# A gated-attention kernel on one core: the level of 16 tokens goes to ScalarE, and the items beside the levels get a new order

## The chip, the cores and the metric

The kernel runs on one core of a Trainium2 chip. The metric is the device time of one execution in microseconds (us). A core has TensorE (PE in the profile: matmuls, and PEld: its weight loads), VectorE (DVE), ScalarE (ACT), GpSimd (POOL) and a queue that issues DMAs (SP). Each engine works through its own instructions strictly in the order of the program, and waits on semaphores for the others.

## What is computed

```python
# attention part; x is (8 sequences, 1024 tokens, 128), 8 heads of 64
xn = layernorm(layernorm(x)) * gamma + beta
q, k, v = heads(xn @ Wq), heads(xn @ Wk), heads(xn @ Wv)
alpha = sigmoid(heads(xn @ Wa + ba))
k = k / max(norm(k), 1e-12)
def step(S, (q_t, k_t, v_t, a_t)):            # over the 1024 tokens
    S = a_t[..., None] * S + k_t[..., None] * v_t[..., None, :]
    return S, einsum('bhji,bhj->bhi', S, q_t)
x = x + layernorm(out @ Wo + residual)
# then a mixture of 8 experts (2 chosen per token) and a shared expert, again with layernorm and residual
```

## The kernel before, in words

The attention part takes 16 groups `g` of 512 tokens (`NT` = 4 tiles of 128 tokens), two groups to a sequence. Each group is done in two halves `c`; a half has two pairs `i` of heads. The decayed scores inside a tile of 128 tokens are built by doubling. At level `l` (runs of `LEVELS[l]` = 1, 2, 4, 8, 16, 32, 64 tokens) TensorE multiplies the keys with the queries (`level`, L652 to L680) into one of the two PSUM buffers `L`, and VectorE multiplies keys and queries in `Z` with the products of the gates, `TT` (`update`, L905 to L916; GpSimd makes `TT` in `gate_products`). Level `l + 1` reads that `Z`.

The scores of a level then have to be kept. Up to `BLOCKS`, so for runs of 1 to 16 tokens, VectorE does it with a masked copy of 128x512 into the compact buffer `AC` (`merge`, L918 to L939). When that is full, ScalarE copies `AC` into the score matrix `AT` in two instructions of 64x1024 (`spread`, L793 to L801). The levels of 32 and 64 tokens ScalarE copies straight from `L` into `AT`, one instruction for each block of rows (`place`, L781 to L791). `within_tiles` then multiplies `AT` with the values.

A step is `(c, l)`: two levels' worth of matmuls for `i` = 0, 1 and then, on TensorE, the items that the table `BESIDE` gives for that step. They fill the time in which VectorE updates `Z`. An item is `(kind, later, n)`, for group `g + later`: `k`, `q`, `a` and `v` are projections (three matmuls of 512 columns each, L290 to L292), `s` the sums of squares of the keys (L635), `t` and `x` transposes (L627), `l` the router's logits (L631), `r` a transpose of keys (L650), `kv` the products of keys and values (L642), `w` `within_tiles` (L698), `f` `from_states` (L713), `o` the output projection (L298).

What orders the work around the change:

- All items but `w`, `f` and `o` write one of the two PSUM banks `PJ` in turn. An item waits until the item two places ahead of it has been read (`bank_free`). The reader is ScalarE (`take`) for `k`, `q`, `a`, `x`, `t`, `l` and `r`, VectorE for `v` (`scale_values`), `s` (`key_squares`) and `kv` (`states`).
- ScalarE's program follows the same steps: at each step first `spread` (at `l == BLOCKS`) and `place` (from `BLOCKS` on), then `take` for the step's items, then whatever is fixed to the step: `apply` makes `XHAT` at (0, 2), `XH2` at (0, 3) (`fed_tiles`), `OSUM` at (1, 4), `X1` at (1, 5). The take of an `f` item copies `OB` to `OT` (L751), and the first `o` item waits for that copy.
- VectorE's program does at each step both updates, then the merge, then `states` at (0, 1) and (1, 1), `key_squares` at (0, 3) and (1, 4), `scale_values` at (0, 5), (0, 6) and (1, 0).

The mixture of experts follows the attention part in blocks of its own, which the change leaves alone.

```python
                        for b in range(0, P, 2 * sz):
                            got = bank_of(g, c, l)[b:b + sz, :, 0:2 * NT * sz].rearrange("p h (n i) -> p h n i", i=sz)
                            last = nc.scalar.activation(AT[b:b + sz, :, :, :, b + sz:b + 2 * sz].rearrange("p h j t i -> p h (j t) i"), got, ACT.Copy)
```

Of the kernel before, what the change touches and what calls it, by code (L numbers as in the profile page):

```python
# [27 lines left out]
P = 128  # L28
NT = 4
# [16 lines left out]
LEVELS = [1, 2, 4, 8, 16, 32, 64]  # L46
BLOCKS = LEVELS.index(32)
CB = 64
# [178 lines left out]
def build(nc, x, Wq, Wk, Wv, Wa, ba, Wo, gamma, beta, gate_w, w_gate, w_up, w_down, sw_gate, sw_up, sw_down,  # L227
# [4 lines left out]
    with top:  # L232
# [139 lines left out]
        with att:  # L372
# [104 lines left out]
            with nc.Block() as block:  # L477
# [58 lines left out]
                def _(v):  # L536
# [23 lines left out]
            STEPS = [(g, c, l) for g in range(NG) for c in range(2) for l in range(NL)]  # L560
# [26 lines left out]
            with nc.Block() as block:  # L587
# [3 lines left out]
                def _(pe):  # L591
# [61 lines left out]
                    def level(g, c, l, i):  # L653
# [3 lines left out]
                        else:  # L657
                            pe.wait_ge(s.up, up(g, c, l - 1, i))
                        if l >= 2:
                            pe.wait_ge(s.merged, mg(g, c, l - 2))  # L660
                        elif half(g, c):
                            pe.wait_ge(s.placed, pl(g, c - 1, l + BLOCKS))
                        for t in range(NT):
                            for b in range(0, P, CB if l < BLOCKS else 2 * sz):
                                for h in range(2):
                                    cols, n = slice(t * P + b, t * P + b + CB), (i * NT + t) * HC
                                    if l == 0:
                                        out = bank[b:b + CB, h, n:n + HC]
                                        last = nc.tensor.matmul(out, keys(p, h, cols), of_fours(p, h, 0, cols, True), start=True, stop=True)
                                    elif l == 1:  # L670
                                        out = bank[b:b + CB, h, :].rearrange("p (x n) -> p x n", x=2)[:, :, n:n + HC]
                                        last = nc.tensor.matmul(out, keys(p, h, cols), of_fours(p, h, 2, cols, False), start=True, stop=True)
                                    elif l < BLOCKS:
                                        out = bank[b:b + CB, h, n:n + HC]
                                        seconds = queries(p, h, cols).rearrange("p (m two s) -> p m two s", two=2, s=sz)[:, :, 1, :]
                                        last = nc.tensor.matmul(out, keys(p, h, cols), seconds, start=True, stop=True)  # L676
                                    else:
                                        out = bank[b:b + sz, h, (i * NT + t) * sz:(i * NT + t + 1) * sz]
                                        last = nc.tensor.matmul(out, keys(p, h, slice(t * P + b, t * P + b + sz)),  # L679
                                                                queries(p, h, slice(t * P + b + sz, t * P + b + 2 * sz)), start=True, stop=True)  # L680
# [61 lines left out]
                def _(act):  # L742
# [39 lines left out]
                    def place(g, c, l):  # L782
# [5 lines left out]
                        for b in range(0, P, 2 * sz):  # L788
                            got = bank_of(g, c, l)[b:b + sz, :, 0:2 * NT * sz].rearrange("p h (n i) -> p h n i", i=sz)
                            last = nc.scalar.activation(AT[b:b + sz, :, :, :, b + sz:b + 2 * sz].rearrange("p h j t i -> p h (j t) i"), got, ACT.Copy)  # L790
# [19 lines left out]
                    for g, c, l in STEPS:  # L810
# [11 lines left out]
                        elif (c, l) == (1, 4) and g:  # L822
                            act.wait_ge(s.out_root, g)
                            apply(PLAIN[ATTENDED], lambda t: OSUM[:, t, :], lambda t: OSUM[:, t, :]).then_inc(s.normed, 1)
                        elif (c, l) == (1, 5) and g < NG - 1:
                            if g:
                                act.wait_ge(s.wo_read, g)
                            apply(PLAIN[COMING], tile_of(g + 1), lambda t: X1[:, (g + 1) % 2, t, :]).then_inc(s.x1_ready, 1)
# [74 lines left out]
                def _(v):  # L903
# [77 lines left out]
                    for g, c, l in STEPS:  # L981
                        for i in range(2):
                            update(g, c, l, i)
                        if (c, l) == (1, 0) and g:
                            add_residual(v, s, OB[0], (g - 1) % 2, g)
                        if l < BLOCKS:
                            merge(g, c, l)
# [9 lines left out]
                        elif (c, l) == (0, 6):  # L997
                            scale_values(g, 1)
                            scale_values(g, 2)
                        elif (c, l) == (1, 0):  # L1000
                            scale_values(g, 3)
                        elif (c, l) == (1, 1):
# [461 lines left out]
```

## Time and profile before

| | us |
|---|---|
| median of 3 runs | 1450.25 |
| lowest, highest | 1449.38, 1460.84 |
| the profiled execution's own time | 1452.99 |
| its span, first to last instruction | 1451.2 |
| TensorE busy in the span | 1322.1 |
| VectorE busy | 1010.3 |
| GpSimd busy | 852.5 |
| ScalarE busy | 824.5 |

The mean granted clock of TensorE is 0.956 of full speed. The attention part's levels run from about 43.5 us to 877.7 us of the span; the rest after it is the mixture of experts. The busy time of an engine says how much work it has, not whether somebody waits for it: that has to be read from the order in which each engine meets its work, step by step, and from the brackets in the timeline, which give the idle time ahead of a row and who ended it.

### The profile page before, as it was taken

Reading aid. Unit: us, or ns where it says so; the run is one execution under the profiler, and the core shown is the slowest. Engines: PE = TensorE matmul, PEld = TensorE weight load, DVE = VectorE, ACT = ScalarE, POOL = GpSimd, SP = SyncE. Lnnn points to the kernel's source line nnn. Section 1 sums busy time; section 2 is a strip of 40 time slices with the busy share of each in tenths; the row PEclk is TensorE's granted clock in tenths of the full one; section 3 lists DMA queues with packets and bytes.
Section 4 is the critical chain, followed back from the end, with each engine's and each line's share of the span. In section 5 each row is a group of like instructions: output and inputs, shape, how many; then the busy total and the mean of one; then the engine's idle time right before and its main releaser. Section 6 shows DMA issues by size and latency. Waiting matters only on the chain. (4 is left out here: it accounts for less than half of the span.)

```text
span 1451.2 us, 49271 instructions
## 1 busy us (share of the span) xinstructions
PE 1322.1 (91%) x20656; PEld 1053.2 (73%) x20656; DVE 1010.3 (70%) x2161; ACT 824.5 (57%) x1512; POOL 852.5 (59%) x934
## 2 busy tenths in 40 slices
PE   1799999999999999999999887699999999999997
PEld 0578777877877777787787775467777777777775
DVE  0687787778778777776877886875565656565564
ACT  2455565565565557556556654365566666665564
POOL 2643674574475467456546625466666767676665
PEclk9898999989999999999999987899999999999998
DMA  8000000000000000000000000000000000000000
GB/s 228 7 4 3 3 3 3 3 3 3 4 3 3 3 3 4 3 4 3 3 3 3 3 3 1 1 8 8 9 8 8 7 7 7 7 7 14 7 8 15
DMA packets 17688, 15.56 MB, mean 11 GB/s; under 512 B 2785, under 2 KB 14929, under 8 KB 17489
## 3 DMA queue, kind: packets, MB, share of 16 engines
q1 hardware_dynamic: 17488, 12.65, 3.1%
q8 instruction: 156, 2.56, 0.8%
q14 instruction: 44, 0.35, 0.1%
HBM read 8.45 MB, written 4.19 MB: 9 GB/s over the span
## 5 line engine op out<-in xcount | busy, mean ns | idle before, releaser
L1307 POOL TENSOR_TENSOR HGL<-HG,HGH 128x512 fp32r<-128x512 f32 x224 | 289.6, 1297 | 175.3 <-ACT HGH L1252 172.9
L916 DVE TENSOR_TENSOR Z<-Z,TT 128x512 f32<-128x512 f32 x384 | 272.4, 750 | 89.9 <-PE L L679 79.5
L1343 DVE TENSOR_TENSOR TU<-SG,U 128x512 f32<-128x512 f32 x176 | 119.9, 681 | 146.0 <-PE U L292 80.2
L1259 ACT ACTIVATE SG<-G 128x512 f32<-128x512 f32 x224 | 133.1, 594 | 115.8 <-PE G L292 115.8
L1252 ACT ACTIVATE HGH<-HG 128x512 fp32r<-128x512 f32 x224 | 140.8, 629 | 61.2 <-DVE HG L1347 56.6
L757 ACT ACTIVATE Z<-PJ 128x512 f32<-128x512 f32 x64 | 38.4, 600 | 185.4 <-PE PJ L292 185.4
L853 POOL TENSOR_TENSOR Z<-Z,AL 128x512 f32<-128x512 f32 x64 | 87.9, 1383 | 64.1 <-ACT Z L763 36.4
L1347 DVE TENSOR_TENSOR HG<-TU,C 128x512 f32<-128x512 f32 x176 | 120.9, 687 | 6.1
L290 PE MATMUL PJ<-XH,WL 128*128 128x512 f32 x192 | 100.5, 523 | 26.7 <-PEq L477 17.0
L676 PEld LDWEIGHTS L<-Z 64*64 64x64 f32 x6144 | 102.3, 138 | 22.9 <-DVE Z L916 19.7
L676 PE MATMUL L<-Z 64*64 64x32 f32 x6144 | 113.4, 223 | 2.5 <-DVE Z L916 2.3
L421 POOL TENSOR_SCALAR VAR<-MVA 128x4 f32<-128x4 f32 x47 | 22.9, 487 | 155.8 <-DVE MVA L409 153.5
L939 DVE COPY_PREDICATED AC<-MASK,L 128x512 f32<-128x512 uint32 x128 | 109.9, 858 | 1.1
L290 PE MATMUL G<-XH,GUL 128*128 128x512 f32 x224 | 95.5, 427 | 7.7 <-PEq L1177 4.0
L1206 PE MATMUL Y<-HGH,WDL 128*128 128x512 f32 x224 | 94.0, 420 | 8.2 <-POOL HGL L1307 7.7
L290 PE MATMUL U<-XH,GUL 128*128 128x512 f32 x224 | 91.1, 407 | 9.7 <-DVE TU L1343 9.6
L872 POOL TENSOR_TENSOR RN<-N,HALF 128x16 f32<-128x16 f32 x32 | 94.8, 2961 | 2.5 <-DVE N L945 2.5
L866 POOL TENSOR_TENSOR TT<-TT 128x256 f32<-128x256 f32 (+2 forms) x192 | 86.0, 448 | 15.1
L291 PE MATMUL U<-XL,GUH 128*128 128x512 f32 x224 | 89.8, 401 | 0.0
L291 PE MATMUL G<-XL,GUH 128*128 128x512 f32 x224 | 89.3, 399 | 0.0
L292 PE MATMUL U<-XH,GUH 128*128 128x512 f32 x224 | 89.0, 397 | 0.0
L292 PE MATMUL G<-XH,GUH 128*128 128x512 f32 x224 | 89.0, 397 | 0.0
(187 smaller groups left out, 3240.6 us busy)
## 6 DMA issues: line engine op xcount, KB each, us to landing
out<-X SPq DMA_DIRECT2D x16, 256.0 KB, 2.3
GUR<-in_L_ffn_w_gate SPq DMA_DIRECT2D x1, 704.0 KB, 17.7
GUR<-in_L_ffn_w_up SPq DMA_DIRECT2D x1, 704.0 KB, 6.7
WD<-in_L_ffn_w_down SPq DMA_DIRECT2D x1, 704.0 KB, 6.3
X<-in_L_attn_x SPq DMA_DIRECT2D x1, 256.0 KB, 3.1
Z<-in_L_attn_Wq SPq DMA_DIRECT2D x1, 256.0 KB, 3.3
Z<-in_L_attn_Wk SPq DMA_DIRECT2D x1, 256.0 KB, 3.9
Z<-in_L_attn_Wv SPq DMA_DIRECT2D x1, 256.0 KB, 4.2
```

Source lines behind the costliest of these rows:

```text
L290: nc.tensor.matmul(out, wl, xh, start=True, stop=False)
L291: nc.tensor.matmul(out, wh, xl, start=False, stop=False)
L292: return nc.tensor.matmul(out, wh, xh, start=False, stop=True)
L676: last = nc.tensor.matmul(out, keys(p, h, cols), seconds, start=True, stop=True)
L872: nc.gpsimd.tensor_tensor(RN[:, c, :, :].rearrange("p t h -> p (t h)"), N2[:, c, :, :].rearrange("p t h -> p (t h)"), HALF[:, 0:NT * 4], A ...
L916: nc.vector.tensor_tensor(z, z, run, ALU.mult).then_inc(s.up, 1)
L939: nc.vector.copy_predicated(out, mask, got).then_inc(s.merged, 1)
L1252: nc.scalar.activation(HGH[0:rows, n % RING, :], HG[0:rows, n % RING, :], ACT.Copy).then_inc(s.hgh_done, 1)
L1259: nc.scalar.activation(SG[0:rows, n % 2, :], G[n % 2][0:rows, :], ACT.Silu).then_inc(s.silu_done, 1)
L1307: nc.gpsimd.tensor_tensor(HGL[0:rows, n % RING, :], HG[0:rows, n % RING, :], HGH[0:rows, n % RING, :].bitcast(F32), ALU.subtract).then_inc ...
L1343: nc.vector.tensor_tensor(TU[:, n % 2, :], SG[:, n % 2, :], U[n % 2][:, :], ALU.mult).then_inc(s.tu_done, 1)
L1347: nc.vector.tensor_tensor(HG[:, n % RING, :], TU[:, n % 2, :], C[j][:, :], ALU.mult).then_inc(s.hg_done, 1)
```

## The change

The level of 16 tokens is no longer merged into `AC` by VectorE. `BLOCKS` goes from the index of 32 to that of 16, so `spread` and `place` begin one step earlier, and a new `CORNERS` keeps the form of the matmuls of that level as it was. ScalarE copies the level's four blocks of 16 rows to `AT`. The wait of level 64 for its PSUM buffer is now on `placed`. `BESIDE` has a new order of items, `X1` is made at (1, 3) instead of (1, 5), and `scale_values(g, 3)` stands ahead of the merge of (1, 0).

```diff
-BLOCKS = LEVELS.index(32)
+BLOCKS = LEVELS.index(16)
+CORNERS = LEVELS.index(32)
...
-                      (0, 2): [("k", 0, 3), ("q", 0, 2)],
-                      (0, 3): [("s", 0, 2), ("q", 0, 3), ("s", 0, 3)],
+                      (0, 2): [("k", 0, 3), ("s", 0, 2), ("q", 0, 2)],
+                      (0, 3): [("s", 0, 3), ("q", 0, 3)],
                       (0, 4): [("f", -1, 1), ("v", 0, 0), ("x", -2, 0)],
-                      (0, 5): [("o", -1, 0), ("l", -2, 0), ("v", 0, 1)],
+                      (0, 5): [("o", -1, 0), ("v", 0, 1)],
...
-                      (1, 2): [("k", 1, 0), ("a", 1, 0)],
-                      (1, 3): [("f", 0, 0), ("k", 1, 1)],
-                      (1, 4): [("s", 1, 0), ("q", 1, 0), ("s", 1, 1)],
-                      (1, 5): [("q", 1, 1), ("a", 1, 1)],
-                      (1, 6): [("a", 1, 2), ("a", 1, 3)]}
+                      (1, 2): [("a", 1, 0), ("k", 1, 0)],
+                      (1, 3): [("f", 0, 0), ("k", 1, 1), ("a", 1, 2)],
+                      (1, 4): [("s", 1, 0), ("q", 1, 0), ("l", -2, 0)],
+                      (1, 5): [("a", 1, 1), ("s", 1, 1), ("q", 1, 1)],
+                      (1, 6): [("a", 1, 3)]}
...
-                        if l >= 2:
+                        if l == NL - 1:
+                            pe.wait_ge(s.placed, pl(g, c, l - 2))
+                        elif l >= 2:
                             pe.wait_ge(s.merged, mg(g, c, l - 2))
...
-                            got = bank_of(g, c, l)[b:b + sz, :, 0:2 * NT * sz].rearrange("p h (n i) -> p h n i", i=sz)
+                            if l < CORNERS:
+                                got = bank_of(g, c, l)[b:b + sz, :, 0:2 * NT * HC].rearrange("p h (n m i) -> p h n m i", n=2 * NT, i=sz)[:, :, :, b % CB // (2 * sz), :]
+                            else:
+                                got = bank_of(g, c, l)[b:b + sz, :, 0:2 * NT * sz].rearrange("p h (n i) -> p h n i", i=sz)
...
-                        elif (c, l) == (1, 5) and g < NG - 1:
+                        elif (c, l) == (1, 3) and g < NG - 1:
                             if g:
                                 act.wait_ge(s.wo_read, g)
                             apply(PLAIN[COMING], tile_of(g + 1), lambda t: X1[:, (g + 1) % 2, t, :]).then_inc(s.x1_ready, 1)
...
+                        if (c, l) == (1, 0):
+                            scale_values(g, 3)
                         if l < BLOCKS:
                             merge(g, c, l)
```

The line numbers of the changed kernel are up to 6 higher than those of the kernel before. In the order of each engine's program the change looks as follows; the names are those of the kernel, and where a row is said to be an item of a step, the step is named.

TensorE before, in a group of the middle, from item `q` 2 of step (0, 2) over level (0, 3) with its three items `s`, `q`, `s` to level (0, 4):

```order
L290 MATMUL PJ<-XH,WL 128x512
L291 MATMUL PJ<-XL,WH 128x512
L292 MATMUL PJ<-XH,WH 128x512
L676 MATMUL L<-Z 64x32 x32
L635 MATMUL PJ<-SELH,KSQ 128x2 x4
L290 MATMUL PJ<-XH,WL 128x512
L291 MATMUL PJ<-XL,WH 128x512
L292 MATMUL PJ<-XH,WH 128x512
L635 MATMUL PJ<-SELH,KSQ 128x2 x4
L676 MATMUL L<-Z 64x32 x32
```

The same place in the changed kernel, from item `s` 2 of step (0, 2):

```order
L636 MATMUL PJ<-SELH,KSQ 128x2 x4
L291 MATMUL PJ<-XH,WL 128x512
L292 MATMUL PJ<-XL,WH 128x512
L293 MATMUL PJ<-XH,WH 128x512
L679 MATMUL L<-Z 64x32 x32
L636 MATMUL PJ<-SELH,KSQ 128x2 x4
L291 MATMUL PJ<-XH,WL 128x512
L292 MATMUL PJ<-XL,WH 128x512
L293 MATMUL PJ<-XH,WH 128x512
L679 MATMUL L<-Z 64x32 x32
```

The first `s` now stands ahead of level (0, 3), and the second directly behind it, where a projection stood between.

ScalarE before, from the take of `q` 3 in step (0, 3) to the take of `l` in step (0, 5):

```order
L763 ACTIVATE Z<-PJ 128x128x2x2
L429 ACTIVATE XH<-X,NBA,RSA 128x128 x4
L751 ACTIVATE OT<-OB 128x512 x2
L775 ACTIVATE XT<-PJ 128x512
L799 ACTIVATE AT<-AC 64x16x64 x2
L790 ACTIVATE AT<-L 32x16x32 x2
L777 ACTIVATE LG<-PJ 128x32
```

ScalarE in the changed kernel, at the same place:

```order
L766 ACTIVATE Z<-PJ 128x128x2x2
L430 ACTIVATE XH<-X,NBA,RSA 128x128 x4
L805 ACTIVATE AT<-AC 64x16x64 x2
L796 ACTIVATE AT<-L 16x16x16 x4
L754 ACTIVATE OT<-OB 128x512 x2
L778 ACTIVATE XT<-PJ 128x512
L796 ACTIVATE AT<-L 32x16x32 x2
```

The spread and the four new copies of the level of 16 tokens now stand ahead of the copies of `OB` to `OT`.

ScalarE before, from the take of `f` in step (1, 3) to the takes of `a` 2 and `a` 3 in step (1, 6):

```order
L751 ACTIVATE OT<-OB 128x512 x2
L757 ACTIVATE Z<-PJ 128x512
L758 ACTIVATE KSQ<-PJ 128x512
L763 ACTIVATE Z<-PJ 128x128x2x2
L429 ACTIVATE OSUM<-OSUM,NBA,RSA 128x128 x4
L799 ACTIVATE AT<-AC 64x16x64 x2
L790 ACTIVATE AT<-L 32x16x32 x2
L763 ACTIVATE Z<-PJ 128x128x2x2
L769 ACTIVATE AL<-PJ,BA 128x512
L429 ACTIVATE X<-X,NBA,RSA 128x128 x4
L790 ACTIVATE AT<-L 64x16x64
L769 ACTIVATE AL<-PJ,BA 128x512 x2
```

The same stretch in the changed kernel, up to the take of `a` 1 in step (1, 5):

```order
L754 ACTIVATE OT<-OB 128x512 x2
L760 ACTIVATE Z<-PJ 128x512
L761 ACTIVATE KSQ<-PJ 128x512
L772 ACTIVATE AL<-PJ,BA 128x512
L430 ACTIVATE X<-X,NBA,RSA 128x128 x4
L805 ACTIVATE AT<-AC 64x16x64 x2
L796 ACTIVATE AT<-L 16x16x16 x4
L766 ACTIVATE Z<-PJ 128x128x2x2
L780 ACTIVATE LG<-PJ 128x32
L430 ACTIVATE OSUM<-OSUM,NBA,RSA 128x128 x4
L796 ACTIVATE AT<-L 32x16x32 x2
L772 ACTIVATE AL<-PJ,BA 128x512
```

The take of `q` 0 (L763, now L766) stands behind `a` 2, `X1`, the spread and the four new copies, where it followed `k` 1 directly; the take of `a` 1 stands behind `OSUM` and the level of 32 tokens.

## Rows read from the trace of the kernel before

**Rows 1.** The page, busy time of each engine over the span.
```profile
PE 1322.1 (91%) x20656; PEld 1053.2 (73%) x20656; DVE 1010.3 (70%) x2161; ACT 824.5 (57%) x1512; POOL 852.5 (59%) x934
```

**Rows 2.** Busy time in one stretch: us, PE, PEld, DVE, ACT, POOL, PEclk, DMA, GB/s.
```profile
43.50:877.70 834.20, 782.52 (x18345) 645.60 (x18344) 649.96 (x1392) 479.29 (x845) 467.73 (x549) 0.94 0.01 3
```

**Rows 3.** Waits of PE, 100 to 850 us: total us, times, longest.
```profile
PE PJ L650 <- ACT AL L769: 10.9, 11, 1.0
PE OB L698 <- issue: 7.8, 14, 0.6
PE PJ L631 <- DVE V L956: 7.5, 14, 0.8
```

**Rows 4.** Timeline of PE, steps (0, 0) to (1, 0): start, us, [idle before].
```profile
507.69 1.14 PE L669 MATMUL L<-Z 64*64 64x32 f32 x64
...
519.00 1.14 PE L676 MATMUL L<-Z 64*64 64x32 f32 x64
520.06 1.05 PE L635 MATMUL PJ<-SELH,KSQ 128*128 128x2 f32 x8
520.97 0.48 PE L290 MATMUL PJ<-XH,WL 128*128 128x512 f32 x1
...
521.78 1.05 PE L635 MATMUL PJ<-SELH,KSQ 128*128 128x2 f32 x8
522.76 1.14 PE L676 MATMUL L<-Z 64*64 64x32 f32 x64
...
525.84 0.76 PE L679 MATMUL L<-Z 64*32 64x32 f32 x64
526.53 2.05 PE L298 MATMUL OB<-WO,OT 128*128 128x128 f32 x16
...
535.20 1.14 PE L669 MATMUL L<-Z 64*64 64x32 f32 x64
```

**Rows 5.** Timeline of DVE, steps (0, 1) and (0, 3) of the same group.
```profile
516.81 1.24 DVE L973 SCALAR_TENSOR_TENSOR S<-S,TT,PJ 128x64 f32<-128x64 f32 x6
...
521.57 0.16 DVE L945 TENSOR_SCALAR N<-PJ 128x8 f32<-128x8 f32 x1
```

**Rows 6.** Timeline of ACT, steps (0, 3) to (0, 5) of the same group.
```profile
521.96 0.60 ACT L763 ACTIVATE Z<-PJ 128x512 f32<-128x512 f32 x1 [0.72 <-PE PJ L292]
522.45 1.64 ACT L429 ACTIVATE XH<-X,NBA,RSA 128x128 f32<-128x128 f32 x4
524.65 1.09 ACT L751 ACTIVATE OT<-OB 128x512 f32<-128x512 f32 x2 [0.57 <-PE OB L713]
...
526.44 2.11 ACT L799 ACTIVATE AT<-AC 64x1024 f32<-64x1024 f32 x2
```

**Rows 7.** Groups of ACT by form, 100 to 850 us: count | busy us, mean ns.
```profile
L790 ACT ACTIVATE AT<-L 32x512 f32<-32x512 f32 x58 | 34.0, 587 | 3.0
...
L777 ACT ACTIVATE LG<-PJ 128x32 f32<-128x32 f32 x14 | 2.8, 198 | 5.5 <-PE PJ L631 5.5
```

**Rows 8.** Timeline of PE, steps (1, 3), (1, 5) and the next (0, 0).
```profile
545.42 1.14 PE L676 MATMUL L<-Z 64*64 64x32 f32 x64
...
552.23 1.07 PE L679 MATMUL L<-Z 64*32 64x32 f32 x64
...
558.94 1.14 PE L669 MATMUL L<-Z 64*64 64x32 f32 x64
```

**Rows 9.** Timeline of ACT, steps (1, 3) and (1, 5) of the same group.
```profile
547.53 1.09 ACT L751 ACTIVATE OT<-OB 128x512 f32<-128x512 f32 x2 [1.13 <-PE OB L713]
...
555.48 1.19 ACT L790 ACTIVATE AT<-L 32x512 f32<-32x512 f32 x2
```

**Rows 10.** Timeline of PE, steps (0, 3) to (0, 5) of an early group.
```profile
104.04 1.14 PE L676 MATMUL L<-Z 64*64 64x32 f32 x64
...
107.99 1.61 PE L635 MATMUL PJ<-SELH,KSQ 128*128 128x2 f32 x8 [1.02 <-DVE N L945]
...
114.30 1.03 PE L679 MATMUL L<-Z 64*32 64x32 f32 x64
```

More of the change, by code:

```diff
@@ L658, in level @@
                             pe.wait_ge(s.up, up(g, c, l - 1, i))
-                        if l >= 2:
+                        if l == NL - 1:
+                            pe.wait_ge(s.placed, pl(g, c, l - 2))
+                        elif l >= 2:
                             pe.wait_ge(s.merged, mg(g, c, l - 2))
                         elif half(g, c):
-                            pe.wait_ge(s.placed, pl(g, c - 1, l + BLOCKS))
+                            pe.wait_ge(s.placed, pl(g, c - 1, l + NL - 2))
                         for t in range(NT):
-                            for b in range(0, P, CB if l < BLOCKS else 2 * sz):
+                            for b in range(0, P, CB if l < CORNERS else 2 * sz):
                                 for h in range(2):
@@ L672, in level @@
                                         last = nc.tensor.matmul(out, keys(p, h, cols), of_fours(p, h, 2, cols, False), start=True, stop=True)
-                                    elif l < BLOCKS:
+                                    elif l < CORNERS:
                                         out = bank[b:b + CB, h, n:n + HC]
@@ L999, in _ @@
                             scale_values(g, 2)
-                        elif (c, l) == (1, 0):
-                            scale_values(g, 3)
                         elif (c, l) == (1, 1):
```

## The prediction

> **What bounds the kernel now.** I read the page's busy times first. TensorE leads with 91% of the span, VectorE has 70%, ScalarE 57% [rows 1]. The stretches come next: the attention part holds 834.2 us, TensorE is busy for 782.5 of them at a mean granted clock of 0.94 [rows 2]. Only this part is changed. Then the waits of TensorE: they are few and repeat once per group, up to 1.0 us for an `a` that ScalarE takes late, 0.6 us ahead of `within_tiles`, and 0.5 us on average (7.5 us in 14) ahead of the logits [rows 3]. The timelines give the period: step (0, 0) starts at 507.69 and again at 558.94, so a group takes 51.25 us [rows 4, 8]. TensorE bounds the group, and is fed just in time. What the change can win is these waits; what it can lose is any place where ScalarE or VectorE comes late, because TensorE executes in order and each of its gaps lengthens the group. So I lay the changed group out from the old rows. Times below are us from step (0, 0) of a group; before, (0, 3) starts at 11.31, (0, 4) at 15.07, (0, 5) at 18.15, the first `o` at 18.84, (1, 0) at 27.51 and (1, 3) at 37.73 [rows 4, 8].
>
> **What is removed, and what that is worth.** VectorE loses one masked copy in each of 32 halves. At (0, 4) and (1, 4) nobody waits for that copy, so this is worth nothing by itself. ScalarE gains four copies of 16 rows x 256 elements per half. The trace has no such copy; it lies between 198 ns (32 elements) and 587 ns (512 elements) [rows 7], so four take 0.8 to 2.35 us. By interpolation one takes 198 + 224 x 0.81 = 380 ns, and copies behind each other overlap by about 0.1 us (two of 0.6 take 1.09 [rows 6]), so four take 1.2 to 1.3; I use 1.25. The Trainium skill (ScalarE: Activation LUTs, What ACT_TABLE_LOAD costs) states 186 ns + 0.833 ns for each element and 93 ns of overlap, whatever the number of partitions; by that four take 1.32 us, and no run here has shown it for 16 rows. Cutting a masked copy that lay beside other work into four copies is thus a bad trade by that page too, because its fixed part is paid four times.
>
> **The first half of a group.** The wait for ScalarE at (0, 0), 1.0 us, goes, as its last take comes earlier. But item 2 of (0, 2) needs the bank that `states` reads, and VectorE ends that at 518.05, at 10.36 [rows 5]; (0, 3) at 11.31, with one projection (0.8) ahead of it, already hung on this moment. Nothing in that chain of VectorE is shorter. It starts some 0.5 later, since its statistics of (1, 6) now stand closer to the next (0, 0). So `s` 2 starts at 10.9, with a gap of 1.6 in front of it, and with `s` (0.9) and `q` (0.8 [rows 4]) behind it (0, 3) starts at 12.7 instead of 11.31.
>
> Next, `s` 3 now follows level (0, 3) directly, and its bank is that of `s` 2, which VectorE reads only behind both updates and the merge of (0, 3). Before, that read came at 521.57, 2.57 behind the level's start at 519.00, and a projection stood between [rows 4, 5]. So `s` 3 starts 2.7 behind the level where TensorE is free after 1.06: a gap of 1.6. With `s` 0.95 and `q` 0.85, (0, 4) starts at 17.2 (before 15.07).
>
> Then the largest one. The first `o` waits for ScalarE's copy to `OT`. Behind the projection `q` 3, ScalarE did `q` 0.5, `XH2` 1.55 and `OT` 1.1: 3.2 us, while TensorE needed 3.77 from (0, 4) to `o` [rows 4, 6]. Now the spread (2.1 [rows 6]) and the four copies (1.25) stand ahead of `OT`: 6.5 us. So `OT` is there at 17.2 + 6.6 = 23.8, TensorE at 20.95: a gap of 2.85. From there to (1, 0) it was 8.67 [rows 4]; without the logits and their wait (0.9 + 0.5) it is 7.25. So (1, 0) comes at 31.05 instead of 27.51: **+3.5 us**.
>
> **The second half.** The 0.55 ahead of `within_tiles` goes, as the values of the last tile are scaled before the merge. But `k` 0 needs the bank that `states` reads at (1, 1), and the merge, the scaling, the second updates and `states` form the same chain on VectorE as before, so I give the 0.55 back there: (1, 3) comes 10.3 behind (1, 0), before 10.22.
>
> From (1, 3), TensorE reached (1, 5) in 6.8 us [rows 8], at a reduced clock at the end; with `a` 2 more and `l` for `s` 1 it is at the end of level (1, 5) after 8.3. There `a` 1 waits for the bank of `q` 0. ScalarE starts its take of `f` 2.1 behind (1, 3) [rows 8, 9] and has ahead of the end of `q` 0: `OT` 1.1, `k` 1 1.1, `a` 2 0.6, `X1` 1.55, spread 2.1, four copies 1.25, `q` 0.5 = 8.2, so 10.4: a gap of 2.1. Then `q` 1 waits for the bank of `a` 1. TensorE would come at 12.3 (`a` 0.9, `s` 1.0); ScalarE does the logits 0.15, `OSUM` 1.55, the level of 32 tokens 1.1 [rows 9] and `a` 1 0.6: 13.8, a gap of 1.5. With `q` 1, level (1, 6) and `a` 3 the next (0, 0) comes 16.7 behind (1, 3), before 51.25 - 37.73 = 13.52. So this half gets **+3.3 us**. Without gaps TensorE would need 13.0 there with the logits (0.9) in it, so the 13.52 before held 1.4 us of wait and reduced clock, which are already given back in this sum.
>
> **The sum.** 14 groups have the full first half: 49 us. Group 0 has no `f` and no `o`, group 1 no `XH2`: 1.5 and 2.5 us. 14 groups have the full second half, 46 us; in group 0 `OSUM` is missing: 1.5. The last group has no projections beside its second half, and loses a merge: -1. Sum 100 us.
>
> To this comes the clock. In an early group a gap of 1.02 us ahead of `s` 3 was followed by matmuls at half clock: from (0, 3) to (0, 5) it took 10.26 us, where the middle group takes 6.84 with one item more in it. Of the difference of 3.4, 1.0 is the gap and **2.4 is the clock** [rows 4, 10]. The new gaps are as long or longer. What stands right ahead of a place where ScalarE is awaited costs nothing when it slows; on the path are `s` 3 and `q` 3 (1.1), what follows the first `o` (up to 2.4), and `q` 1, (1, 6) and (0, 0) (1.5): at most 5.0 per group, at least none. I take 0.6 of it, 3.0, since the 1.0 us wait at (0, 0) did not bring the clock down in the middle groups: 14 x 3.0 = 42 us.
>
> The profiled execution took 1452.99: 1453 + 100 + 42 = 1595. It stood 2.7 us above the median of the runs, so **1592 us**. A measurement of this kernel tells about 1% from no change.
>
> **Rivals.**
> - *Gaps, but full clock.* All gaps as above and no fall of the clock: 1453 + 100 - 3 = 1550. For it: the gaps are short. Against it: the row with 1.61 us for eight small matmuls behind a 1.02 us gap [rows 10]. Chance 0.22.
> - *VectorE was what mattered.* The masked copies and the late value scaling were what kept TensorE back, and ScalarE with its 57% takes the copies in its idle time. Then each group sheds 1.0 + 0.55 + 0.5 of waits and the 1.4 of wait and clock in the second half, 3.45 us: 1450 - 14 x 3.45 = 1402. This decides if ScalarE's queue between `q` 3 and `OT` stays under TensorE's 3.77 us, which even copies at no cost don't give (5.3). Chance 0.05.
> - *It cancels.* VectorE's copy chain is shorter than I read it and the new gaps are just what the old ones were: within 1% of 1450. Against it are two rows that the new order alone settles: the read of `s` 2 behind the merge, and the spread ahead of `OT`. Chance 0.04.
> - *Worse.* The full 5.0 of clock in each group and copies at 0.59 each (1.1 more, twice a group): 1450 + 100 + 70 + 31 = 1651. Chance 0.07.
> - The forecast, around 1592, has 0.62.
>
> The range takes the gaps without clock and with cheap copies (0.45 less, twice, in 14 groups: 13, and some 20 for gaps that overlap) at the lower end, 1517, and nearly the worst case at the upper, 1645. Faster by over 1% 0.05, within 1% 0.04, slower 0.91.
>
> **What would show it.** Right, if the profile of the changed kernel has, once a group, idle time of TensorE ahead of L299 ended by ScalarE's L754 (2 to 3.5 us), ahead of `s` L636 ended by VectorE (about 1.6), and ahead of L291 ended by ScalarE in (1, 5) twice (2.1 and 1.5); if the copies of 16 rows take about 0.38 us; if a group takes 58 to 62 us; and if the granted clock of the attention part falls below 0.9. Wrong, if the group stays near 51 us, if TensorE's gaps stand elsewhere, or if ScalarE's queue is no longer than TensorE's between `q` 3 and `o`. The mixture of experts must be unchanged.

## The result, and the profile after

The changed kernel takes 1605.1 us (1601.0 to 1607.9), the kernel before 1452.0: 1.104 times as long, with a 95% interval from 1.099 to 1.110. The forecast was 1592, in a range from 1517 to 1645.

The page of the kernel after, busy time of each engine over the span:

```profile
PE 1396.0 (87%) x20656; PEld 1117.5 (70%) x20656; DVE 1002.5 (62%) x2129; ACT 871.3 (54%) x1640; POOL 850.1 (53%) x934
```

Against [rows 1], the matmuls are as many as before and yet TensorE is busy for 73.9 us longer. VectorE lost 32 instructions and 7.8 us, ScalarE got 128 more and 46.8 us. Two stretches of the span (us, then PE, PEld, DVE, ACT, POOL busy, PEclk, DMA share, GB/s), the attention part and then the experts' part:

```profile
43.50:1030.00 986.50, 854.79 (x18342) 708.71 (x18341) 642.89 (x1369) 526.51 (x974) 465.34 (x549) 0.84 0.01 3
1030.00:1606.00 576.00, 530.46 (x2293) 400.80 (x2284) 357.00 (x751) 331.98 (x648) 373.74 (x370) 0.97 0.03 8
```

The attention part grew from 834.2 [rows 2] to 986.5 us, by 152.3; the experts' part did not change (571.0 us from its first matmul to the end of the span before, 571.9 now). In the attention part TensorE is idle for 131.7 us instead of 51.7, which is 80.0 more, and busy for 72.3 more with the same matmuls, at a mean granted clock of 0.84 instead of 0.94. So a good half of the loss is waiting and a little less than half is the same matmuls at a lower clock. The waits of TensorE from 100 to 980 us (total us, times, longest):

```profile
PE PJ L291 <- ACT Z L766: 33.7, 13, 2.6
PE PJ L636 <- DVE N L951: 24.0, 14, 2.1
PE PJ L636 <- DVE S L979: 18.4, 14, 1.8
PE OB L299 <- ACT OT L754: 16.6, 14, 2.1
PE PJ L291 <- DVE S L979: 9.2, 14, 0.7
PE PJ L291 <- ACT AL L772: 8.3, 14, 2.4
```

None of the waits of [rows 3] is left among them. The new ones are those that the prediction lists, each once in a group: `a` 1 on the take of `q` 0 (2.6 us on average), `s` 3 on the read of `s` 2 (1.7), `s` 2 on `states` (1.3), the first `o` on `OT` (1.2), `k` 0 on `states` (0.7), `q` 1 on the take of `a` 1 (0.6). In order of time, for one group (start, us, and in brackets the idle time ahead):

```profile
532.25 1.62 PE L672 MATMUL L<-Z 64*64 64x32 f32 x64
...
542.40 1.05 PE L636 MATMUL PJ<-SELH,KSQ 128*128 128x2 f32 x8 [0.81 <-DVE S L979]
...
548.07 1.87 PE L636 MATMUL PJ<-SELH,KSQ 128*128 128x2 f32 x8 [1.51 <-DVE N L951]
...
558.39 2.05 PE L299 MATMUL OB<-WO,OT 128*128 128x128 f32 x16 [1.85 <-ACT OT L754]
...
586.15 0.80 PE L291 MATMUL PJ<-XH,WL 128*128 128x512 f32 x1 [2.62 <-ACT Z L766]
...
589.70 0.80 PE L291 MATMUL PJ<-XH,WL 128*128 128x512 f32 x1 [0.40 <-ACT AL L772]
...
594.76 1.14 PE L672 MATMUL L<-Z 64*64 64x32 f32 x64
```

This group takes 594.76 - 532.25 = 62.5 us, against 51.25 in [rows 4, 8]; on average it is 61.7 (986.5 in 16 groups). ScalarE in the same group, from the take of `q` 3 to `OT`, and from the spread of the second half to the take of `a` 1:

```profile
551.46 0.60 ACT L766 ACTIVATE Z<-PJ 128x512 f32<-128x512 f32 x1 [4.61 <-PE PJ L293]
551.96 1.64 ACT L430 ACTIVATE XH<-X,NBA,RSA 128x128 f32<-128x128 f32 x4
553.50 2.11 ACT L805 ACTIVATE AT<-AC 64x1024 f32<-64x1024 f32 x2
555.70 1.53 ACT L796 ACTIVATE AT<-L 16x256 f32<-16x256 f32 x4
557.26 1.08 ACT L754 ACTIVATE OT<-OB 128x512 f32<-128x512 f32 x2
...
581.73 2.12 ACT L805 ACTIVATE AT<-AC 64x1024 f32<-64x1024 f32 x2
583.95 1.53 ACT L796 ACTIVATE AT<-L 16x256 f32<-16x256 f32 x4
585.50 0.60 ACT L766 ACTIVATE Z<-PJ 128x512 f32<-128x512 f32 x1
586.00 0.19 ACT L780 ACTIVATE LG<-PJ 128x32 f32<-128x32 f32 x1
586.22 1.65 ACT L430 ACTIVATE OSUM<-OSUM,NBA,RSA 128x128 f32<-128x128 f32 x4
587.77 1.17 ACT L796 ACTIVATE AT<-L 32x512 f32<-32x512 f32 x2
588.96 0.69 ACT L772 ACTIVATE AL<-PJ,BA 128x512 f32<-128x512 f32 x1
```

In the first stretch no row has a bracket after the first: ScalarE works through 6.9 us without a pause, and TensorE, which comes to `o` at 556.5, waits until 558.39, where [rows 6] had `OT` 2.7 us behind the take of `q` 3. ScalarE had idled 4.61 us before that take; it has the time, but not at that place. In the second stretch the take of `q` 0 ends at 586.1, and TensorE goes on at 586.15. The clock of the same group by stretches (columns as above):

```profile
540.00:543.00 3.00, 2.19 (x58) 1.67 (x50) 2.97 (x10) 1.09 (x2) 2.62 (x5) 1.00 0.03 5
543.00:549.00 6.00, 4.49 (x77) 3.65 (x76) 3.45 (x6) 2.13 (x5) 4.46 (x9) 0.55 0.00 0
549.00:554.00 5.00, 5.00 (x92) 4.25 (x95) 1.50 (x3) 2.54 (x6) 2.93 (x1) 0.51 0.01 3
554.00:586.00 32.00, 26.98 (x679) 22.80 (x671) 20.32 (x42) 19.23 (x36) 7.11 (x7) 0.98 0.01 3
586.00:594.00 8.00, 7.45 (x48) 6.12 (x49) 3.79 (x5) 4.88 (x11) 4.42 (x4) 0.50 0.01 3
```

TensorE runs at the lower of its two levels, 1.2 GHz, from 543.6, about a microsecond behind the wait for `states`, to 553.9, and again from 584.6, which is inside the wait for `q` 0, to 594.8. In the 30 us between, the 1.85 us ahead of `o` brought no such fall.

### The profile page after: what moved, and what is told of

Read it like the earlier page. It is cut to its first block and busy times, and to the rows that moved or that the text cites. A ratio compares the mean times of both kernels' runs of the same rounds, so it can differ in the third digit from the quotient of the medians.

```text
span 1606.0 us, 49382 instructions
## 1 busy us (share of the span) xinstructions
PE 1396.0 (87%) x20656; PEld 1117.5 (70%) x20656; DVE 1002.5 (62%) x2129; ACT 871.3 (54%) x1640; POOL 850.1 (53%) x934
## 5 line engine op out<-in xcount | busy, mean ns | idle before, releaser
L922 DVE TENSOR_TENSOR Z<-Z,TT 128x512 f32<-128x512 f32 x384 | 297.9, 812 | 161.1 <-PE L L682 98.8
L291 PE MATMUL PJ<-XH,WL 128*128 128x512 f32 x192 | 111.1, 579 | 69.3 <-ACT Z L766 33.7
L796 ACT ACTIVATE AT<-L 16x256 f32<-16x256 f32 (+2 forms) x224 | 117.6, 525 | 61.1 <-PE L L682 56.6
L679 PEld LDWEIGHTS L<-Z 64*64 64x64 f32 x6144 | 116.1, 155 | 33.8 <-issue 16.8
L636 PE MATMUL PJ<-SELH,KSQ 128*128 128x2 f32 x512 | 87.7, 293 | 51.8 <-DVE N L951 28.3
L636 PEld LDWEIGHTS PJ<-SELH,KSQ 128*128 128x128 f32 x512 | 87.3, 252 | 64.8 <-DVE N L951 30.3
L679 PE MATMUL L<-Z 64*64 64x32 f32 x6144 | 127.5, 237 | 3.1 <-DVE Z L922 3.1
L951 DVE TENSOR_SCALAR N<-PJ 128x8 f32<-128x8 f32 x64 | 10.5, 164 | 176.2 <-PE PJ L636 174.3
L766 ACT ACTIVATE Z<-PJ 128x512 f32<-128x512 f32 x64 | 38.2, 597 | 128.1 <-PE PJ L293 127.7
L291 PEld LDWEIGHTS PJ<-XH,WL 128*128 128x128 f32 x192 | 43.0, 224 | 88.3 <-ACT Z L766 35.1
L760 ACT ACTIVATE Z<-PJ 128x512 f32<-128x512 f32 x64 | 38.4, 600 | 113.1 <-PE PJ L293 113.1
```

Of the source, the lines that this page charges most:

```text
L291: nc.tensor.matmul(out, wl, xh, start=True, stop=False)
L636: last = nc.tensor.matmul(bank[:, t * 2:t * 2 + 2], KSQ[:, n % 2, t * P:(t + 1) * P], SELH[:, :], start=True, stop=True)
L922: nc.vector.tensor_tensor(z, z, run, ALU.mult).then_inc(s.up, 1)
```

## The experiments

Ratios are times divided by those of the kernel before on the same chip. Diffs are against the changed kernel where nothing else is said.

**Levels or order.** Two kernels split the change. The first has the new place of the level of 16 tokens, with `BESIDE`, `X1` and `scale_values` as before:

```diff
 against the kernel before
-BLOCKS = LEVELS.index(32)
+BLOCKS = LEVELS.index(16)
+CORNERS = LEVELS.index(32)
...
```

> The level of 16 tokens goes to ScalarE as in the change, but the items, X1 and the scaling of the last values stand where they stood before. Theory (ScalarE's queue is late for TensorE, and the new places of the s items add waits of their own): only the queue part is left. The first o of a group still waits for OT, by 2 to 3 us, with matmuls at half clock behind it, and the second half loses 1 to 2 us more around q 0, a 2 and a 3: 1500 to 1545 us. Rival (the copies and the earlier spread are harmless, the new order of items is the whole loss): within 15 us of the 1452 before, no idle time of TensorE ahead of the output projection.

Measured 1514.9 us, 1.042 (1.034 to 1.049). Waits of TensorE from 100 to 850 us:

```profile
PE PJ L291 <- DVE S L979: 18.0, 14, 1.7
PE PJ L291 <- ACT Z L766: 14.5, 13, 1.2
PE OB L299 <- ACT OT L754: 10.1, 6, 2.3
```

The largest is the wait of item 2 of (0, 2) for `states`, 1.3 us in every group: the wait of 1.0 at (0, 0) is all but gone (0.7 us in all), and this one has come in its place. One for a `q` is in nearly all groups, that for `OT` in six only, though the theory had it in all. The rival, that the copies are harmless, falls: the level's move costs 4% by itself, within the theory's range. But most of it is not waiting. Over the span TensorE is idle for 14.9 us more than before and busy for 44.2 us more. A first half with a wait of 2.07 us for `OT`, and one with none (columns as above):

```profile
707.92:736.34 28.42, 25.34 (x598) 21.65 (x597) 19.11 (x46) 15.75 (x31) 20.69 (x27) 1.00 0.01 3
538.11:571.28 33.17, 31.42 (x598) 26.78 (x597) 21.21 (x49) 16.92 (x32) 21.69 (x28) 0.79 0.01 2
```

The half that waits runs at full clock and is the faster one by 4.75 us. All four halves with a wait of 2.0 us or more for `OT` take 28.4 to 28.5 us, and those without it 32.2 to 33.4 at a clock of 0.79 to 0.84. At half clock TensorE comes to `o` so late that `OT` is there, and loses more than the wait.

The second has all the rest of the change and leaves `BLOCKS` at 32:

```diff
 against the kernel before
                       (0, 2): [("k", 0, 3), ("s", 0, 2), ("q", 0, 2)],
                       (0, 3): [("s", 0, 3), ("q", 0, 3)],
...
                       (1, 5): [("a", 1, 1), ("s", 1, 1), ("q", 1, 1)],
                       (1, 6): [("a", 1, 3)]}
...
```

> The new order of items, X1 at (1, 3) and the earlier scaling, but VectorE still merges the level of 16 tokens, and spread and place begin at the level of 32. Theory: the gap ahead of o is gone, the two gaps around the s items of the first half stay (1.3 and 1.7 us per group, with half clock behind them), and so does one ahead of q 1: 1480 to 1530 us. Rival (the order is the whole loss): 1590 to 1605. Other rival (the order is harmless, ScalarE's load is the whole loss): 1440 to 1460.

Measured 1573.9 us, 1.081 (1.074 to 1.088), above what the theory gave and below the rival's 1590. The waits:

```profile
PE PJ L290 <- ACT AL L769: 37.6, 12, 3.9
PE PJ L635 <- DVE N L945: 21.8, 13, 2.0
PE PJ L635 <- DVE S L973: 17.0, 13, 1.8
```

The two around the `s` items are as expected and the one at `o` is gone. But `q` 1 waits 3.1 us for the take of `a` 1, which now stands behind `OSUM`, the spread and the copies of the next level. I had expected a wait there, and not of this size. So the order alone costs twice as much as the level, and the two losses don't add up (4.2% and 8.1% against 10.4%). A likely reason, which no run separates: the spread stands ahead of `q` 0 in the whole change and ahead of `a` 1 here, never ahead of both.

**The `s` items.** Once put back in the changed kernel, once moved alone in the kernel before:

```diff
-                      (0, 2): [("k", 0, 3), ("s", 0, 2), ("q", 0, 2)],
-                      (0, 3): [("s", 0, 3), ("q", 0, 3)],
+                      (0, 2): [("k", 0, 3), ("q", 0, 2)],
+                      (0, 3): [("s", 0, 2), ("q", 0, 3), ("s", 0, 3)],
```

> The change, with the items of (0, 2) and (0, 3) as before, so that a projection stands between the two s items again. Theory: the 1.7 us ahead of the second s goes, the wait for states stays at item 2 of (0, 2), now a q; the clock stays up longer, so the wait ahead of o grows to about 2.5. Net 1.5 to 3 us per group: 1565 to 1585 us. Rival (the wait at o takes all of it back, since ScalarE's queue sets the end of the first half): within 8 us of 1605.

> The kernel before, with nothing but the items of (0, 2) and (0, 3) as in the change: one s ahead of level (0, 3), the other directly behind it. Theory: 0.5 us more at item 2 of (0, 2), 1.6 us ahead of the second s, and half clock behind it for some 6 us, of which little is hidden here since ScalarE is not late: 3 to 4.5 us per group in 16 groups, 1500 to 1525 us. Rival (the gap is taken back by TensorE arriving later at all that follows): 1450 to 1470 us.

Put back: 1550.9 us, 1.066 (1.058 to 1.073), 54 us less than the changed kernel and below the theory's 1565. Moved alone: 1509.0 us (from 1497.9 to 1523.2), 1.039 (1.032 to 1.046), some 50 us more than before, as the theory had it. The same edit is worth about the same in both surroundings, as far as times that far apart tell, but it is not made of the same things: put back, TensorE's idle time falls by 25.0 us and its busy time by 28.9; moved alone, in the profiled execution (the fastest), idle time grows by 32.9 and busy time by 12.0. The waits of the first, then of the second:

```profile
PE PJ L636 <- DVE N L951: 11.2, 12, 1.0
...
PE OB L299 <- ACT OT L754: 2.6, 3, 1.2
```

```profile
PE PJ L635 <- DVE N L945: 24.5, 14, 2.5
PE PJ L290 <- ACT Z L763: 16.6, 13, 1.8
```

With the `s` items back, the wait for `OT` did not grow to 2.5 us, as I had expected, but nearly vanished. The reason is in the order: `q` 3 then stands ahead of `s` 3, and ScalarE starts its run from `q` 3 to `OT` earlier by all that TensorE spends on `s` 3: in one group the take of `q` 3 starts at 521.35, 2.0 us ahead of level (0, 4), where the changed kernel has it 0.1 behind. The clock has a part in it too. In that group TensorE is at half clock from the gap of 1.00 us ahead of `s` 3 on, and `o` does not wait; in the next group, behind the same gap of 1.00 us, the clock holds, and `o` waits 1.16 us. The other two gaps of the first half become smaller or stay: `s` 3 still waits 0.9 us instead of 1.7, and item 2 of (0, 2), now `q` 2, still waits for `states`. Moved alone, the `s` items also bring 1.3 us, where it was 0.4, at `a` 2 of (1, 6), which waits for the take of `q` 1. I had not foreseen this. The kernel before runs at half clock just ahead of that place (0.50 from 553 to 555) and this one at full (1.00 from 524 to 528), so it comes there sooner.

**ScalarE's order.** `OT` ahead of the spread at (0, 4) in one kernel, all takes of a step ahead of spread and place in another:

```diff
+                        early = [it for it in plan[g, c, l] if (c, l) == (0, 4) and it[0] == "f"]
+                        for it in early:
+                            take(it)
                         if l == BLOCKS:
                             spread(g, c)
                         if l >= BLOCKS:
                             place(g, c, l)
                         for it in plan[g, c, l]:
-                            take(it)
+                            if it not in early:
+                                take(it)
```

> The change, with ScalarE's copies to OT at (0, 4) ahead of the spread and of the copies of the 16-token level. Theory: the 1.2 us of idle time ahead of o goes, and nothing else waits for the later spread: 1 to 2.5 us per group with the clock, 1570 to 1592 us. Rival (the later spread makes the next merge or the transposes late instead): within 8 us of 1605, with a new wait behind it.

Measured 1589.3 us, 1.092 (1.085 to 1.099): 16 us less, inside the theory's range. The wait for `OT` is gone; 16.6 us of it had stood in the profile. The one new wait, for the values behind the first `o`, is smaller (5.6 us in 11 groups).

```diff
+                        for it in plan[g, c, l]:
+                            take(it)
                         if l == BLOCKS:
                             spread(g, c)
                         if l >= BLOCKS:
                             place(g, c, l)
-                        for it in plan[g, c, l]:
-                            take(it)
```

> The change, with ScalarE's takes of a step ahead of that step's spread and place, at every step. Theory (a fixed order on ScalarE makes TensorE wait): the waits ahead of o (1.2 us per group) and ahead of a 1 (2.6) go, but a 1 is then taken behind the spread, the 16-token copies and OSUM, so q 1 waits about 2.4 us instead of 0.6: net 2.5 to 4.5 us per group with the clock, 1545 to 1575 us. Rival (the waits are only the visible side of ScalarE being overloaded in the second half, whatever its order): within 10 us of the 1589 that the f-first kernel took.

Measured 1594.8 us, 1.094 (1.088 to 1.099). That is the rival's number, not the theory's. Its waits:

```profile
PE PJ L291 <- ACT AL L772: 34.9, 12, 4.4
...
PE L L682 <- ACT AT L796: 7.7, 11, 1.1
```

The waits at `o` and `a` 1 went as expected, but `q` 1 waits 2.9 us and level 64 now waits for the copies of the 16-token level, whose PSUM buffer it needs. In both orders tried, TensorE waits for the task that ScalarE does last.

**The price of the copies.** One block of four is copied; three blocks of the level of 16 tokens are left out of the score matrix:

```diff
-                        for b in range(0, P, 2 * sz):
+                        for b in range(0, P, 2 * sz) if l >= CORNERS else (0,):
```

> The change, with only one of the four 16-row copies of the level of 16 tokens (three blocks of that level are left out of the score matrix). It takes 1.15 us out of ScalarE's queue ahead of OT and again ahead of q 0. Theory (every us of ScalarE's queue there is a us of the group): 1.15 off the wait of a 1 and as much off that of o where it is that long, 1.5 to 3 us per group with the clock: 1565 to 1585 us. Rival (the copies are hidden, the spread or the order alone makes the waits): 1595 to 1605 us.

Measured 1572.3 us, 1.079 (1.074 to 1.084): 33 us less. The waits for `q` 0 and for `OT` from 100 to 850 us, which take 28.4 and 14.3 us there in the changed kernel:

```profile
PE PJ L291 <- ACT Z L766: 14.3, 11, 1.6
PE OB L299 <- ACT OT L754: 1.4, 3, 0.7
```

Three copies of 0.37 us in 28 halves are 31 us. Over the span TensorE is idle for 36.6 us less and busy as long as in the changed kernel (1398.1 and 1396.0 us). What is taken out of ScalarE's queue ahead of `OT` and `q` 0 comes off the total one to one, as far as intervals of 0.5% each way tell. The rival (hidden copies) falls.

Not run apart are the items of the second half, `X1` at (1, 3) and the earlier scaling of values. The order without them costs 3.9%, with them 8.1%, so an estimate for the three together is 4%.

**Looking for a kernel that beats both.** Five attempts of this study to relieve the places that the waits name. In the kernel before, ScalarE's takes first in the second half only, and VectorE's statistics of the experts' input at (1, 5):

```diff
 against the kernel before
-                        if (c, l) == (0, 0) and g >= 2:
-                            v.wait_ge(s.x_new, g - 1)
-                            statistics(link, FED, tile_of(g - 2), s.x2_stat)
+                        if (c, l) == (1, 5) and g:
+                            v.wait_ge(s.x_new, g)
+                            statistics(link, FED, tile_of(g - 1), s.x2_stat)
...
+                        first = plan[g, c, l] if c else []
...
```

> The kernel before, with its items and its levels, but in the second half of a group ScalarE's takes ahead of spread and place, and VectorE's statistics of the input to the experts at (1, 5), where it idles, instead of (0, 0), where its chain up to states holds TensorE. Theory: the waits at (1, 6) and (0, 0) (1.3 us) go and the chain to states is 1.25 us shorter, so they are not met again at (0, 2): 0.8 to 1.4 us per group, 1430 to 1442 us against 1452. Rival (the next wait, of s 3 or of the values' scaling, takes it all): within 5 us of the kernel before.

Measured 1514.8 us, 1.038 (1.034 to 1.043): far slower than both the theory and the rival. The waits:

```profile
PE L L669 <- ACT AT L790: 18.3, 13, 1.5
PE PJ L650 <- ACT AL L769: 15.2, 13, 1.2
```

The level of 1 token of the next group writes the PSUM buffer out of which ScalarE copies the level of 32 tokens, and that copy is late now. This is like the takes first above: another order on ScalarE chose who waits. It is not the whole: TensorE is idle for 24.5 us more than before and busy for 37.5 us more. What the moved statistics add to it, this run does not separate.

Next, `X1` moved to (1, 1), where ScalarE idles; then the statistics on VectorE moved as well; then the values of tile 3 ahead of the merge:

```diff
 against the kernel before
-                        elif (c, l) == (1, 5) and g < NG - 1:
+                        elif (c, l) == (1, 1) and g < NG - 1:
```

> The kernel before, with X1 made at (1, 1), where ScalarE idles for some 5 us, instead of (1, 5), inside its fullest stretch. Theory (TensorE's waits in the second half are ScalarE's queue, in units of its length): the waits of 0.4 at (1, 6) and 1.0 at (0, 0) go; but states on VectorE sets item 2 of (0, 2), so most comes back there as a wait for S: 0.2 to 0.5 us per group, 1443 to 1451 us against 1455. Rival (nothing in the second half waits for that length): the same within 3 us, with the wait of 1.0 at (0, 0) still there.

Measured 1451.5 us, 1.000 (0.998 to 1.003), where the theory's upper end (1451) and the rival meet; the wait tells them apart, as the one of 1.0 at (0, 0) is gone.

```profile
PE PJ L290 <- DVE S L973: 17.3, 15, 1.3
```

In its place 1.2 us on average stand at item 2 of (0, 2), where VectorE ends `states` no earlier than before. A wait of the profile was moved, not removed.

```diff
 against the kernel with X1 at (1, 1)
-                        if (c, l) == (0, 0) and g >= 2:
-                            v.wait_ge(s.x_new, g - 1)
-                            statistics(link, FED, tile_of(g - 2), s.x2_stat)
...
-                        elif (c, l) == (1, 6) and g < NG - 1:
-                            v.wait_ge(s.in_root, g + 1)
-                            statistics(link, COMING, tile_of(g + 2), s.in_stat)
+                        elif (c, l) == (1, 6) and g:
+                            v.wait_ge(s.x_new, g)
+                            statistics(link, FED, tile_of(g - 1), s.x2_stat)
+                        if (c, l) == (0, 5) and g < NG - 1:
+                            v.wait_ge(s.in_root, g + 1)
+                            statistics(link, COMING, tile_of(g + 2), s.in_stat)
```

> As the kernel with X1 at (1, 1), and on VectorE the statistics of the next input at (0, 5) and those of the experts' input at (1, 6), which takes 1.25 us out of the chain from (0, 0) to states. Theory: the waits given back at (0, 2) go as well: 0.8 to 1.3 us per group against the kernel before, 1435 to 1444 us. Rival (the s items and the clock take it back): within 4 us of the kernel with X1 at (1, 1) alone.

Measured 1468.4 us, 1.010 (1.007 to 1.013): slower, by neither the theory nor the rival. The wait for `S` fell to 1.4 us in all. But the logits now wait longer, 14.1 us in all against 7.5 in [rows 3]. The stretch from 100 to 850 us of this kernel, then of the kernel before:

```profile
100.00:850.00 750.00, 713.03 (x16183) 589.24 (x16182) 568.29 (x1227) 423.96 (x755) 424.10 (x489) 0.92 0.01 3
```

```profile
100.00:850.00 750.00, 711.48 (x16609) 587.10 (x16606) 584.53 (x1268) 434.09 (x775) 430.92 (x506) 0.95 0.01 3
```

TensorE is busy for as long and gets through 2.6% fewer matmuls, at a clock of 0.92 instead of 0.95. So other waits took the gain back (over the span TensorE is idle for 128.1 us, before for 129.1), and the clock made it a loss (busy 25.8 us longer, in an execution that took 1477.8, the longest of six). Why the clock is lower here is not settled.

```diff
 against the kernel with X1 and the statistics moved
+                        if (c, l) == (1, 0):
+                            scale_values(g, 3)
                         if l < BLOCKS:
                             merge(g, c, l)
```

> As the kernel with both, and the values of tile 3 scaled ahead of the merge of (1, 0) as in the change. Theory: 0.55 us ahead of the products of scores and values go, and come back ahead of a 0, which waits for states: within 4 us of the kernel without this edit. Rival (the 0.55 us are a net gain): 6 to 9 us faster than that.

Measured 1472.4 us, 1.015 (1.012 to 1.018), 4 us from the kernel without it. As the theory had it, the 0.55 us ahead of `within_tiles` are gone from its waits, and come back at (1, 2), to which most of this row belongs:

```profile
PE PJ L290 <- DVE S L973: 11.2, 22, 0.7
```

Last, the level of 16 tokens on ScalarE with all the room made for it: old items, `OT` first, `X1` at (1, 1), statistics moved.

```diff
 against the levels-only kernel
-                        elif (c, l) == (1, 5) and g < NG - 1:
+                        elif (c, l) == (1, 1) and g < NG - 1:
...
+                        early = [it for it in plan[g, c, l] if (c, l) == (0, 4) and it[0] == "f"]
```

> The level of 16 tokens on ScalarE in the old order of items, with OT ahead of the spread, X1 at (1, 1) and the statistics moved. Theory (the move to ScalarE costs where its queue is awaited; with the room made it costs only the copies ahead of q 0): a wait of about 1 us ahead of q 1, with some half clock behind it, 1455 to 1490 us. Rival (the earlier merges freed on VectorE pay once ScalarE has room): 1425 to 1440 us, below the kernel with X1 and the statistics moved alone.

Measured 1505.6 us, 1.036 (1.033 to 1.040), outside of both. `q` 1 waits 1.1 us as expected; what was not expected is the wait for the logits, whose `PJ` bank and operand come late:

```profile
PE PJ L291 <- ACT Z L766: 16.0, 15, 1.2
PE PJ L632 <- DVE V L966: 13.4, 5, 3.2
PE PJ L632 <- ACT XT L778: 12.2, 8, 1.6
```

`XT` is now behind the spread and the copies, which I had not counted. No version of this study beats the kernel before by more than its measurement tells.

**Waiting and clock, side by side.** The pages of the profiles give TensorE's busy time and the span, all with 20656 matmuls. What each kernel has more of than the kernel before (idle 129.1 us, busy 1322.1), in us:

| kernel | idle | busy |
|---|---|---|
| the change | +80.9 | +73.9 |
| level only | +14.9 | +44.2 |
| order only | +58.2 | +69.8 |
| `s` items only | +32.9 | +12.0 |
| change, `s` items back | +55.9 | +45.0 |
| change, `OT` first | +69.3 | +66.9 |
| change, takes first | +78.9 | +67.4 |
| change, one block | +44.3 | +76.0 |
| takes and statistics | +24.5 | +37.5 |
| `X1` and statistics | -1.0 | +25.8 |
| level, with room | +20.7 | +33.9 |

The busy time has no fixed ratio to the waiting. What TensorE waits for is explained above by edits that move it; busy time grew in every kernel of the table, also in the one that waits no longer than the kernel before, and what decides the clock is open.

## Why the prediction came out right

The mechanism was the one named: ScalarE works in program order, and the spread and four copies were put ahead of two things that TensorE is about to need; the `s` items lost the projection between them; and the clock falls on top. The number, 1592 against 1605, owes a part to luck, as two terms were off by some 30 and 40 us in opposite directions. By the steps of the prediction:

- *What is removed is worth nothing.* VectorE is 7.8 us less busy, and nothing got faster by it. The kernel with nothing but the level moved is 4.2% slower, though that is the very edit that unloads VectorE. That fits, and is not a test by itself: no run drops VectorE's copy and gives ScalarE none of the work.
- *Four copies of 16 x 256.* 0.37 us each and 1.53 for the four, against 1.25 assumed. They don't overlap, while the pairs of 128x512 do. By the Trainium skill (ScalarE: Activation LUTs, What ACT_TABLE_LOAD costs) an estimate is 399 ns each and, with 93 ns of overlap, 1.32 for the four; the single duration of 374 ns is 6% less, and the overlap does not show. The page has its figures for tiles of 128 partitions; that the number of partitions matters little is a reading of the rows (32x512 in 587 ns [rows 7], 128x512 in 600).
- *The first half.* `s` 2 waits 1.3 us (1.6 forecast), `s` 3 1.7 (1.6). The wait ahead of `o` is 1.2, not 2.85. This term was mis-sized: I laid out full-speed matmuls up to `o`, but TensorE runs a part of them at half clock after the two earlier gaps and so arrives later, in the group shown 5.2 us behind (0, 4) and not 3.77. The prediction said so in its clock part (what stands ahead of an awaited ScalarE costs nothing when it slows) and did not take it off the gap.
- *The second half.* `a` 1 waits 2.6 us (2.1 forecast). ScalarE is through with `q` 0 at 10.3 behind (1, 3), where the forecast had 10.4; TensorE comes sooner, after 7.7 and not 8.3. `q` 1 waits 0.6 (1.5): `a` 1 and `s` 1 run at half clock between the two and take 3.1 us, not 1.9. `k` 0 waits 0.7 (0.5), so the 0.55 ahead of `within_tiles` was given back as said.
- *The clock.* I took 42 us, and the sum of 100 has 1.0 us a group of reduced clock as given back, so the forecast was a net 28; TensorE's busy time grew by 72. The share of 0.6 rests on one row where the clock had held. The row with the fall was read too low as well: the early group's 10.26 us lack the transposes that the middle group's 6.84 hold (0.5 us), so its clock cost 2.9 and not 2.4. The forecast gaps come to 108 us in 14 groups (new 1.6, 1.6, 2.85, 2.1, 1.5 and 0.5, which is 10.15; old 1.0, 0.55, 0.5 and the 0.4 at (1, 6), which is 2.45), and idle time grew by 80. The two errors cancel for the most part and leave 13 us: of what the matmuls lost to the clock, a part stood where I had put waiting. The sum was better than its terms.

The rival *gaps, but full clock* falls with a clock of 0.84. *VectorE was what mattered* and *it cancels* fall with the levels-only kernel and with the waits. *Worse* (1651) had the clock about right with its 70 us, and was too much all the same, since slow matmuls and gaps share the same time and a copy takes 0.37 us and not 0.59.

## What to carry to other kernels

Before work goes to an engine with a lower busy share, lay out what stands behind the new place in that engine's program and who waits for it: here an engine that is 57% busy had no room at the two places where it mattered, and each us taken out there again gave a us back. When the busiest engine is fed in order, two small producers that share a buffer and have one consumer need other work between them. And a wait taken away at one step has to be followed to the next thing that bounds the same engine; here it stood some 8 us further on, at least as long as before. Last, a wait that appears or vanishes is not yet a loss or a gain: where the clock had fallen ahead of it, TensorE came later, did not wait, and was slower.

## What the runs showed of the hardware

- In one group of the changed kernel TensorE went to 1.2 GHz twice for some 10 us: from 543.6, behind a gap of 0.81 us and the eight two-column matmuls of `s`, with a gap of 1.51 us inside that stretch; and from 584.6, inside a gap of 2.62 us. A gap of 1.85 us between them had no fall behind it. In the kernel with the `s` items back a gap of 1.00 us ahead of `s` 3 had a fall behind it in one group (0.50 from 524) and none in another (1.00 from 582 to 588). The kernel before falls to 0.50 from 501 to 502 and is at 0.55 to 504.5 with no gap in the 10 us ahead. With TensorE's idle time the same over the span (128.1 and 129.1 us), the mean clock from 100 to 850 us was 0.92 with `X1` and the statistics moved and 0.95 before. So the length of gaps alone does not tell it.
- Four copies of 16 rows x 256 elements on ScalarE take 1.53 us, 0.37 each, and don't overlap; nor do two of 32x512 (1.17, 0.58 each). Two of 128x512 take 1.08, where each is listed with 0.6.
